# Inputs of the four-bit feed-forward stages quantised in four parts instead of two

### What is the reference?

```python
    def _L1_ffn_ref(x, w_gate, w_up, w_down):
        BLOCK = 16
        _GRID = jnp.array([0.0, 0.5, 1.0, 1.5, 2.0, 3.0, 4.0, 6.0], dtype=jnp.float32)
        _MID = jnp.array([0.25, 0.75, 1.25, 1.75, 2.5, 3.5, 5.0], dtype=jnp.float32)
        def fp4_quant_dequant(x):
            xb = x.reshape(shape[:-1] + (shape[-1] // BLOCK, BLOCK))
            scale = jnp.maximum(jnp.max(jnp.abs(xb), axis=-1, keepdims=True) / 6.0, 1e-12)
            xn = xb / scale
            idx = jnp.searchsorted(_MID, jnp.abs(xn))
            return (_GRID[idx] * jnp.sign(xn) * scale).reshape(shape)
        def fp4_linear(x, w):
            return jnp.einsum('bsk,nk->bsn', fp4_quant_dequant(x), fp4_quant_dequant(w))
        h = silu(fp4_linear(x, w_gate)) * fp4_linear(x, w_up)
        return fp4_linear(h, w_down)
```

### What does the change do?

The helper class takes a number of parts. The input is quantised in four parts of four tiles. Part 0 starts as soon as four tiles are normalised; the parts are interleaved on VectorE; products 0 to 3 stand behind the last subtraction. TensorE does tiles 0 and 1 behind the first group of transposes instead of the second, and ScalarE's order follows. `grp` is the kernel's own helper for a group of four tiles. The quantisation of the hidden values and of the weights stays in two parts.

```diff
     def __init__(self, c, st, name, nb, parts=2):
...
-        self.c, self.nb, self.half = c, nb, (slice(0, nb // 2), slice(nb // 2, nb))
+        self.c, self.parts = c, parts
+        self.part = [slice(k * nb // parts, (k + 1) * nb // parts) for k in range(parts)]
...
     def scales(self, e, call, k):
-        h, s = self.half[k], self.s
-        e.wait_ge(s["amax"], 2 * call + k + 1)
+        h, s = self.part[k], self.s
+        e.wait_ge(s["amax"], self.parts * call + k + 1)
...
-    fx, fh = Fp4(c, st, tag + "x", NT * D // BLOCK), Fp4(c, st, tag + "h", 4 * FQ // BLOCK)
+    fx, fh = Fp4(c, st, tag + "x", NT * D // BLOCK, NG), Fp4(c, st, tag + "h", 4 * FQ // BLOCK)
...
-    def eight(t, k):
-        return blocks(t[:, 8 * k:8 * k + 8, :].rearrange("p t d -> p (t d)"))
+    def group(t, g):
+        return blocks(grp(t, g).rearrange("p t d -> p (t d)"))
...
         # GpSimd
-            for k in range(2):
-                fx.rescale(e, eight(zq, k), 0, k, s["zq"])
+            for g in range(NG):
+                fx.rescale(e, group(zq, g), 0, g, s["zq"])
...
         # VectorE
-            e.wait_ge(ln["out"], 2 * GT)
-            fx.largest(e, eight(zn, 0), 0, 0)
-            fx.scales(e, 0, 0)
-            fx.inverse(e, 0, 0)
-            fx.scaled(e, eight(zn, 0), 0, 0)
-            fx.binade(e, 0, 0)
-            e.wait_ge(ln["out"], 4 * GT)
-            fx.largest(e, eight(zn, 1), 0, 1)
+            def front(g):
+                fx.scales(e, 0, g)
+                fx.inverse(e, 0, g)
+                fx.scaled(e, group(zn, g), 0, g)
+                fx.binade(e, 0, g)
+
+            def largest(g):
+                e.wait_ge(ln["out"], GT * g + GT)
+                fx.largest(e, group(zn, g), 0, g)
+
+            largest(0)
+            front(0)
+            largest(1)
             fx.add(e, 0, 0)
             fx.scales(e, 0, 1)
             fx.subtract(e, 0, 0)
             fx.inverse(e, 0, 1)
-            fx.scaled(e, eight(zn, 1), 0, 1)
+            fx.scaled(e, group(zn, 1), 0, 1)
+            largest(2)
             fx.binade(e, 0, 1)
-            product(0)
+            front(2)
             fx.add(e, 0, 1)
-            product(1)
+            largest(3)
             fx.subtract(e, 0, 1)
-            product(2)
-            product(3)
+            front(3)
+            fx.add(e, 0, 2)
+            fx.subtract(e, 0, 2)
+            fx.add(e, 0, 3)
+            fx.subtract(e, 0, 3)
+            for t in range(4):
+                product(t)
...
         # TensorE
             for g in range(NG):
-                e.wait_ge(s["zq"], g // 2 + 1)
+                e.wait_ge(s["zq"], g + 1)
                 transpose_group(c, e, zq, 4 + g, g).then_inc(s["turned"], 1)
-                if g == 1:
+                if g == 0:
                     gate_up(0)
                     gate_up(1)
...
         # ScalarE
             fx.step_act(e, 0, 0)
             fx.step_act(e, 0, 1)
             take(0)
-            take(1)
+            fx.step_act(e, 0, 2)
+            fx.step_act(e, 0, 3)
             silu(0)
             silu(1)
+            take(1)
             take(2)
             take(3)
```

More of the change, by code:

```diff
@@ L1483, with __init__ @@
     MAGIC = 1.5 * 2 ** 22
-    def __init__(self, c, st, name, nb):
+    def __init__(self, c, st, name, nb, parts=2):
         def sb(n, shape):
             return st.enter_context(c.nc.sbuf_tensor(f"{name}_{n}", shape, F32))
-        self.c, self.nb, self.half = c, nb, (slice(0, nb // 2), slice(nb // 2, nb))
+        self.c, self.parts = c, parts
+        self.part = [slice(k * nb // parts, (k + 1) * nb // parts) for k in range(parts)]
         self.amax, self.inv, self.nscale = sb("amax", [P, nb]), sb("inv", [P, nb]), sb("nscale", [P, 2, nb])
@@ L1494, in wide @@
     def wide(self, t, k):
-        h = self.half[k]
+        h = self.part[k]
         return t[:, h].unsqueeze(2).broadcast_to([P, h.stop - h.start, BLOCK])
     def largest(self, e, x, call, k):
-        e.tensor_reduce(self.amax[:, self.half[k]], x, AX, ALU.max, apply_absolute_value=True).then_inc(self.s["amax"], 1)
+        e.tensor_reduce(self.amax[:, self.part[k]], x, AX, ALU.max, apply_absolute_value=True).then_inc(self.s["amax"], 1)
     def scales(self, e, call, k):
-        h, s = self.half[k], self.s
-        e.wait_ge(s["amax"], 2 * call + k + 1)
+        h, s = self.part[k], self.s
+        e.wait_ge(s["amax"], self.parts * call + k + 1)
         e.tensor_scalar(self.nscale[:, call % 2, h], self.amax[:, h], -1.0 / 6.0, -1e-12, ALU.mult, ALU.min)\
@@ L1508, in inverse @@
     def inverse(self, e, call, k):
-        h, s = self.half[k], self.s
-        e.wait_ge(s["scale"], 2 * call + k + 1)
+        h, s = self.part[k], self.s
+        e.wait_ge(s["scale"], self.parts * call + k + 1)
         e.reciprocal(self.inv[:, h], self.nscale[:, call % 2, h]).then_inc(s["inv"], 1)
     def scaled(self, e, x, call, k):
-        e.wait_ge(self.s["inv"], 2 * call + k + 1)
-        e.scalar_tensor_tensor(self.y[:, self.half[k]], x, -1.0 + 2.0 ** -22, self.wide(self.inv, k), ALU.mult, ALU.mult)\
+        e.wait_ge(self.s["inv"], self.parts * call + k + 1)
+        e.scalar_tensor_tensor(self.y[:, self.part[k]], x, -1.0 + 2.0 ** -22, self.wide(self.inv, k), ALU.mult, ALU.mult)\
             .then_inc(self.s["y"], 1)
     def binade(self, e, call, k):
-        h, u = self.half[k], mybir.dt.uint32
-        e.wait_ge(self.s["y"], 2 * call + k + 1)
+        h, u = self.part[k], mybir.dt.uint32
+        e.wait_ge(self.s["y"], self.parts * call + k + 1)
         e.tensor_scalar(self.mag[:, h].bitcast(u), self.y[:, h].bitcast(u), 0x7F800000, None, ALU.bitwise_and)\
@@ L1525, in step_act @@
     def step_act(self, e, call, k):
-        h = self.half[k]
-        e.wait_ge(self.s["mag"], 2 * call + k + 1)
+        h = self.part[k]
+        e.wait_ge(self.s["mag"], self.parts * call + k + 1)
         e.activation(self.step[:, h], self.mag[:, h], ACT.Relu, bias=self.c.neg_magic[:, 0:1], scale=self.MAGIC)\
@@ L1533, in step_dve @@
     def step_dve(self, e, call, k):
-        h = self.half[k]
-        e.wait_ge(self.s["mag"], 2 * call + k + 1)
+        h = self.part[k]
+        e.wait_ge(self.s["mag"], self.parts * call + k + 1)
         e.tensor_scalar(self.step[:, h], self.mag[:, h], 1.0, self.MAGIC, ALU.max, ALU.mult).then_inc(self.s["step"], 1)
     def add(self, e, call, k, offset=MAGIC):
-        h = self.half[k]
-        e.wait_ge(self.s["step"], 2 * call + k + 1)
+        h = self.part[k]
+        e.wait_ge(self.s["step"], self.parts * call + k + 1)
         e.scalar_tensor_tensor(self.r[:, call % 2, h], self.step[:, h], offset, self.y[:, h], ALU.add, ALU.add)\
@@ L1548, in subtract @@
     def subtract(self, e, call, k, offset=MAGIC):
-        h = self.half[k]
-        e.wait_ge(self.s["sum"], 2 * call + k + 1)
+        h = self.part[k]
+        e.wait_ge(self.s["sum"], self.parts * call + k + 1)
         r = self.r[:, call % 2, h]
@@ L1556, in rescale @@
     def rescale(self, e, q, call, k, done):
-        e.wait_ge(self.s["rounded"], 2 * call + k + 1)
-        e.tensor_tensor(q, self.r[:, call % 2, self.half[k]], self.wide(self.nscale[:, call % 2], k), ALU.mult).then_inc(done, 1)
+        e.wait_ge(self.s["rounded"], self.parts * call + k + 1)
+        e.tensor_tensor(q, self.r[:, call % 2, self.part[k]], self.wide(self.nscale[:, call % 2], k), ALU.mult).then_inc(done, 1)
 def blocks(t):
@@ L1598, in quantise @@
         e.wait_ge(self.padded, 2)
-        f, x = self.fp4, [blocks(self.rows[:, :])[:, h] for h in self.fp4.half]
+        f, x = self.fp4, [blocks(self.rows[:, :])[:, h] for h in self.fp4.part]
         for k in range(2):
@@ L1617, in rescale @@
     def rescale(self, e):
-        for k, h in enumerate(self.fp4.half):
+        for k, h in enumerate(self.fp4.part):
             self.fp4.rescale(e, blocks(self.rq[:, :])[:, h], 0, k, self.quant)
```

### Where does the old version spend its time?

How to read it: one execution, slowest core, us unless ns; L and a number is a source line. 1 busy time by engine, 2 the same in 40 slices (tenths; PEclk the granted TensorE clock), 3 DMA queues, 4 the chain that set the end, 5 groups by cost and what they waited for, 6 DMA issues and landing times. The chain is left out here.

```text
span 2533.3 us, 42070 instructions
## 1 busy us (share of the span) xinstructions
PE 2116.5 (84%) x15601; PEld 1298.1 (51%) x15601; DVE 1747.3 (69%) x4120; ACT 1204.7 (48%) x2004; POOL 561.1 (22%) x422
## 2 busy tenths in 40 slices
PE   4999999997899988899978888888864678888746
PEld 2677777776544434544446666666642411111434
DVE  5677777774655455545567777777777789999667
ACT  2555555551454431444433343333323389999633
POOL 2333333331200002000023434334431200000221
PEclk9899999998899996899989999999986889999978
DMA  1000000000064430254420000000000050000000
GB/s 60 11 12 12 12 12 7 12 12 24 12 156 119 119 83 1 68 139 119 116 63 22 21 9 21 21 11 21 21 0 0 14 174 17 34 17 17 20 0 17
DMA packets 75349, 102.80 MB, mean 41 GB/s; under 512 B 27835, under 2 KB 54259, under 8 KB 69235
## 3 DMA queue, kind: packets, MB, share of 16 engines
q1 hardware_dynamic: 65971, 100.35, 14.9%
q10 hardware_dynamic: 9216, 0.27, 0.2%
HBM read 90.10 MB, written 10.49 MB: 40 GB/s over the span
## 5 line engine op out<-in xcount | busy, mean ns | idle before, releaser
L2458 DVE TENSOR_REDUCE qc_mx<-ps 128x1 f32<-128x1024 f32 x256 | 298.9, 1217 | 19.1 <-PE ps L2474 19.0
L2433 ACT ACTIVATE qc_E<-ps,qc_mx 128x1024 f32<-128x1024 f32 x256 | 285.0, 1115 | 29.3 <-DVE qc_mx L2458 29.2
L1186 DVE TENSOR_TENSOR moe_sg<-moe_sg,moe_us 128x512 f32<-128x512 f32 x192 | 132.2, 692 | 222.8 <-ACT moe_us L1283 222.8
L1279 ACT ACTIVATE moe_sg<-ps 128x512 f32<-128x512 f32 x192 | 114.7, 597 | 191.3 <-PE ps L1235 191.0
L2474 PE MATMUL ps<-qa_qs,qa_ks 64*128 64x512 bf16 x512 | 155.5, 393 | 54.0 <-ACT qc_E L2433 45.0
L1235 PE MATMUL ps<-moe_zT,moe_w 128*128 128x512 f32 x384 | 198.7, 599 | 0.0
L1238 PE MATMUL ps<-moe_zT,moe_w 128*128 128x512 f32 x384 | 197.9, 597 | 0.0
L1245 PE MATMUL ps<-moe_sg,moe_w 128*128 128x512 f32 x384 | 192.2, 592 | 0.0
L2483 PE MATMUL ps<-qc_E,qc_vz 128*32 128x512 f32 x1024 | 142.1, 629 | 6.3 <-DVE qc_vz L2452 3.5
L2474 PEld LDWEIGHTS ps<-qa_qs,qa_ks 64*128 64x128 bf16 x512 | 28.0, 95 | 227.5 <-ACT qc_E L2433 211.8
L1283 ACT ACTIVATE moe_us<-ps 128x512 f32<-128x512 f32 x192 | 114.7, 597 | 52.8 <-PE ps L1238 52.8
(11 more groups left out here) (417 smaller groups left out, 4547.2 us busy)
## 6 DMA issues: line engine op xcount, KB each, us to landing
moe_cb<-moe_rows SPq DMA_DIRECT2D x30, 768.0 KB, 5.6
moe_cb<-moe_rows SPq DMA_DIRECT2D x32, 512.0 KB, 6.5
moe_cb<-moe_rows SPq DMA_DIRECT2D x30, 256.0 KB, 5.8
moe_w<-in_moe_w SPq DMA_DIRECT2D x48, 128.0 KB, 2.1
gdn_Ab<-gdn_blocks SPq DMA_DIRECT2D x16, 256.0 KB, 3.2
la_W<-in_la_W SPq DMA_DIRECT2D x16, 256.0 KB, 2.9
qa_qs<-qk_rows SPq DMA_DIRECT2D x8, 512.0 KB, 4.0
qa_ks<-qk_rows SPq DMA_DIRECT2D x8, 512.0 KB, 5.0
```

The source lines that it names most:

```text
L1186: e.tensor_tensor(sg[:, r, :], sg[:, r, :], us[:, r, :], ALU.mult).then_inc(s["au"], 1)
L2433: e.activation(E[:, t % 3, h, :], slot(u), ACT.Exp, bias=mx[:, u % 8:u % 8 + 1], accum_out=zs[:, u % 8:u % 8 + 1]).then_inc(s["drained"], 1)
L2458: e.tensor_reduce(mx[:, u % 8:u % 8 + 1], slot(u), AX, ALU.max, negate=True).then_inc(s["mx"], 1)
```

### How fast was the old version?

| | before |
|---|---|
| time, median of 3 runs | 2533.89 us (2531.21 to 2534.75) |
| profiled execution: its own time, its span | 2535.4 us, 2533.3 us |
| TensorE busy | 2116.5 us (84%) |
| VectorE busy | 1747.3 us (69%) |
| ScalarE busy | 1204.7 us (48%) |
| GpSimd busy | 561.1 us (22%) |
| second four-bit stage: the statistics start at | 2437.73 us |
| its two block maxima of the input start at | 2444.75 and 2448.68 us |
| product(0) and product(1) on VectorE | 0.52 us each |

### Did it help?

Change in run time: -0.54%.

The changed kernel takes 2519.65 us (median of 5 runs, 2518.34 to 2520.07) against 2533.89 us: ratio 0.9946, 95% interval 0.993 to 0.9962, so 14.2 us less. The ratio and its interval leave out one much slower execution of the kernel before (3269.06 us); the median of its other four is 2533.4 us, by which the gain is 13.7 us.

A forecast was written before the change was run, and what follows sets the result against it. VectorE's order, with its wait for the first silu, was taken to bound each four-bit stage's opening. Gains of 6.1 us per stage, 12.2 in all, less 0.7 for clock and loop, gave 2522 us, range 2518 to 2527.

The forecast's parts named there:

- What bounded the opening: Opening of each four-bit stage: VectorE's order sets it, from 2444.75 to 2464.7 us in the second stage, 4.97 idle.
- a smaller last rescale: Behind the last subtraction: half a rescale on GpSimd remains, 1.0 instead of 1.9 us.
- fewer transposes behind it: TensorE behind the last rescale: four transposes instead of eight, 1.0 instead of 2.0 us.
- the removed wait: VectorE in the second stage: 4.97 us idle in front of product(0), waiting for the first silu, leave the path.
- The mis-sized term: VectorE's path in the second stage: 15.6 us instead of 20.0, last subtraction ending near 2460.4 instead of 2464.7.
- the 0.06 us of the prediction: VectorE's quantisation: estimated fixed cost of each of 14 extra instructions, adding 0.9 us.
- The contention: VectorE's quantisation: three of four GpSimd rescales meet VectorE work, costing about 2.1 us instead of 1.4.
- The gain of a stage: Each four-bit stage's opening: tile 2's gate product starts 6.1 us earlier, 12.2 us in all for both.
- less 0.35 for the clock: Both stages: 0.7 us in all taken off the gain for a less even start of clock and loop.
- The way to a slower kernel: Loop behind the opening: TensorE's clock stays low, product pairs take 1.38 us, ending near 2540 us; chance of slower 0.02.
- Stages outside the change: Code behind the openings: the steady loop is unchanged; no gain was counted outside the two openings.

### Why was the prediction right in the main and where it missed?

The forecast was 2522 us, with 2518 to 2527 as range; the kernel takes 2519.65 us. Point by point:

- **What bounded the opening.** The input of each four-bit stage was quantised in two halves before the change and in four parts after it. The prediction said that VectorE's order sets the opening of each four-bit stage (from its first statistics to the first block maximum of its hidden values), and that 4.97 us in it are idle time: the product of tile 0 on VectorE stands ahead of the last addition of the second half and waits for the first silu. This wait is the main cause of the measured gain, and it is shown: with the products of tiles 0 and 1 moved behind the last subtraction and the two halves kept, the kernel took 2520.55 us (ratio 0.9948, interval 0.9931 to 0.9965), as the whole change does (0.9946), and the two openings fell from 71.9 to 60.2 us. The parts, with ScalarE and TensorE in their new order, shorten the same wait on their own: with these two products put back in their old places in the changed kernel it was 1.24 us in the second stage, and the kernel took 2524.44 us. Most of that is VectorE coming to the product later (21.2 instead of 18.5 us into the stage), not the silu starting earlier (22.0 instead of 23.0).
- **What the four parts bring.** The prediction counted a smaller last rescale and fewer transposes behind it beside the removed wait. These two are real: between the last subtraction's end and tile 2's gate product lie 2.1 us instead of 3.8. But the parts cost about as much on VectorE: with the halves kept and the products moved, the last subtraction ends 22.2 us into the stage, with the whole change 23.3. Tile 2's product starts 1.1 us earlier with the parts (25.4 against 26.5 us), and TensorE's clock takes back more than that: from there to the first maximum 5.7 us go by instead of 3.6, so that the opening with the parts is 31.1 us and without them 30.1.
- **The mis-sized term.** The path on VectorE from the first block maximum to the end of the last subtraction was put at 15.6 us and is 16.3 (2434.27 to 2450.56). The three meetings with the rescales on GpSimd cost 1.9 us (2.1 were forecast) and a wait for the rounding step of ScalarE 0.2. What is left, 14.2 us, is the arithmetic: 1.6 us more than in halves, not 0.9. That is 0.11 us on average for each of the 14 extra instructions that the parts make (28 instead of 14); the 0.06 us of the prediction is in no run. A scaling of 128x1024 takes 1.22 us, one of 128x512 0.69 us and not 0.61, so two of them take 0.16 us more; as some instructions start before the one ahead has ended, the path loses a little less. By the Trainium skill, page "VectorE: DVE Perf Modes", section "The TRN2 errata", an operation on SBUF data pays a fixed cost per instruction, and an fp32 tensor_tensor of N elements takes (N + 151)/0.96 ns; that is 0.69 us for 512 and 1.22 us for 1024. The scalings in this trace agree with both.
- **The contention.** The prediction took it that VectorE slows down while GpSimd rescales, as the second scaling before shows with 2.59 instead of 1.22 us. The trace after shows which instructions that holds for: scalings and a subtraction, with two inputs in SBUF, take up to 2.1 times as long when the rescale has started first, while the reciprocal, which has one input (0.35 us at 2445.15 as elsewhere), and the products of tiles 0 and 1, which have one of two inputs in PSUM (0.94 us for both), keep their time. An addition that had started before the rescale kept its time too, and the rescale took 1.44 us instead of 1.06. That agrees with the Trainium skill, page "GPSIMD Engine Reference", section "Specifications", which has GpSimd's SBUF interface shared with VectorE instructions that have two SBUF inputs.
- **The gain of a stage.** 6.1 us were forecast for each opening, less 0.35 for the clock. 4.7 and 5.1 us were measured. In the second stage tile 2's gate product starts 5.4 us earlier, not 6.1, and from there to the first maximum of the hidden values 5.7 us go by where it was 5.4.
- **The way to a slower kernel.** The prediction named TensorE's clock staying at its lower level (1.2 GHz, a granted clock of 0.50) well into the loop, with pairs of products at 1.38 us. The clock does fall, from 1.00 to 0.50 between the products of tile 1 and those of tile 2, and three of the four pairs for tiles 2 and 3 take 1.38 us; it is up again when the first maximum of the hidden values starts, and the loop behind takes 59.1 us, as before (59.4). It did not cost much against the kernel before, since that one had 0.50 there too (its pair for tile 2 takes 1.38 us as well). But it is what the change leaves unused in its openings: with repeated transposes that keep TensorE at work both openings were 28.6 us instead of 31.0, though the kernel's time stayed the same (2519.41 against 2519.7 us). The Trainium skill, page "TensorE: Matmul & The Clock Gate", section "What's actually happening", says that the clock is throttled by default and that activity releases it; both this fall and its absence agree.
- **Stages outside the change.** The prediction took them as unchanged. Two profiles of either kernel have the query attention, which lies between the two four-bit stages, at 384.7 and 382.6 us before and 381.1 and 381.2 after, and the start of the first four-bit stage at 1910.2 and 1909.3 us before and 1908.7 and 1908.5 after. Of the 15.8 and 13.4 us between the spans of these profiles, the two openings are 9.8 and 9.5 us and the rest of the four-bit stages 1.0 and 1.8; 5.0 and 2.1 us lie in code that the change does not touch, where executions of one kernel differ by 2 us. Kernels with the changed first stage had both forms of the query attention (381.1 to 384.9 us). Why the two profiles of the changed kernel have the shorter form was not settled.
- **How near the number came.** That 2519.65 us lies only 2.4 us below the forecast of 2522 is in part luck. The openings gained 9.8 us and not 12.2, and the 4 to 6 us that came from the rest of the four-bit stages and from code outside the change stood in no term of the prediction.

### What carries over to other kernels?

Before cutting a stage into finer parts, look for the one instruction in an in-order engine's list that waits for a long chain elsewhere while work behind it is ready: moving two products behind the last subtraction took away the wait that the finer parts only shorten on their own, with an edit of four lines. In this kernel the finer parts paid off mainly behind the last subtraction (a smaller last rescale, fewer last transposes: 2.1 us instead of 3.8), and each extra instruction and each meeting with a GpSimd pass over SBUF is to be counted against that (0.11 us each, and 1.9 us for three meetings). Where the new order leaves a gap on TensorE, look at the granted clock behind it: here the products that followed the gap ran at the lower level.

### What was not expected of the hardware?

The granted clock fell from 1.00 to 0.50 behind a stretch in which TensorE worked 0.48 of 2 us, through a mean of 0.69 while it worked 1.12 of the next 2 us, and was at 0.50 while it worked 1.54 and 2.00 of the two after that; twenty extra transposes in that gap shortened each opening by 2.4 to 2.5 us, all costs included.

When a rescale on GpSimd met a two-input instruction on VectorE, the one that started later paid for nearly the whole overlap. Two scalings and a subtraction of 128x512, 0.69 us alone, ended 0.54 to 0.55 us behind the rescale that had started first, and the scaling of 128x1024 before, 1.22 us alone, 1.07 us behind it. The third rescale, which started while an addition was under way, took 1.44 us instead of 1.06 and ended 0.92 us behind the addition.

And a gain of 4.9 us in two stages (the openings with the extra transposes) did not show in the kernel's time: in that kernel's profile everything outside the openings took 6 us more than in the changed kernel's, 3.7 of it in the query attention, and why is open.
